# A graph network kernel: node-to-row map by indirect DMAs in place of one-hot matmuls, with new step orders in two stages

### What does this kernel compute?

```
edge_index = jnp.stack([src, dst])
h = jnp.maximum(_layernorm(x, axis=-1), 0.0)
x = x + _L0_gnn_ref(h, L0_gnn_Ws, L0_gnn_bs, edge_index, edge_type_5)     # 5 relations, mean per destination
h = jnp.maximum(_layernorm(x, axis=-1), 0.0)
x = x + _L1_gnn_ref(h, edge_index, edge_type_16, ...)                     # two layers:
    # m = (x @ W[et])[src] / count(et, dst);  x = lrelu(layernorm(segment_sum(m, dst) + x @ root + bias))
```

### What was edited?

The map becomes an integer tensor in DRAM, node_row, one number for each of the 50,000 nodes. SyncE fills it with -1 at the start. In stage P GpSimd stores the row number of each destination into it, four indirect DMAs of 125 numbers a pass; the index is out of bounds for an edge that is not the last of its destination, and that number is not stored. In stage A GpSimd reads it for each source, four indirect DMAs of 125 numbers a pass, and copies what was found one pass later. The one-hot matrices, their matmuls, their transposes and the reductions go away, and so do the steps T and L1 to L4. Copies of indices ahead of the gathers move a pass earlier, the counts are saved by one copy and not by four, and ORDER_P and ORDER_A are new.

```diff
-        ORDER_P = steps_in("C0 X0 Z0 X1 C1 Z1 C2 Y0 Z2 C3 T0 X2 Y1 T1 Y2 T2 Z3 X3 Z4 T3 Z5 Y3 Y4 X4 X5 C4 Z6 Y5 "
-                           "X6 T4")
-        ORDER_A = steps_in("G0 E0 Z0 X0 Y0 L0 X1 L1 L2 E1 Z1 Z2 Y1 X2 Y2 Z3 G1 Y3 Z4 X3 E2 Y4 L3 E3 Z5 X4 G2 "
-                           "I0 X5 Z6 Y5 X6 L4 I1 G3 E4 Z0' Z1' L5 Z2' Y0' E5 X0' L6 G4 Z3' E6 X1' Y1' G5 X2' "
-                           "Z4' X3' Y2' G6 Y3' Z5' X4' L7 E7 G7 Y4' E8 X5' Y5' Z6' X6'")
+        ORDER_P = steps_in("Z2 C0 X0 Z0 Y0 X1 Z3 C1 Z1 Y1 C2 Y2 Y3 X2 C3 Z4 Y4 Z5 C4 X3 Y5 X4 Z6 X6 X5")
+        ORDER_A = steps_in("X0 Y0 Z0 E1 Z2 E0 Y1 Y2 Z1 G0 X2 E2 Z5 X4 X1 Z4 Z3 Y5 X0' Y3 X3 Y4 E3 G1 L0 X5 X6 "
+                           "I0 X1' E4 Z2' Z0' L6 L5 Z6 Y0' G3 E6 Z5' E5 G2 Z1' Z3' X2' G4 Y2' Y1' X4' G5 X3' Z4' "
+                           "G6 E7 Y3' Z6' X6' X5' Y5' E8 L7 I1 G7 Y4'")
...
+            sp.dma_start(node_row.rearrange("(p c) o -> p (c o)", p=P), no_row[:, :]).then_inc(tab_cleared, 16)
...
+            def next_indices(ap, i, q, n):
+                nc.gpsimd.tensor_copy(nowidx[:, q, 0:n], column(ap, i)).then_inc(now_ready, 1)
...
+            def next_rows(i, q):
+                if type(i) is not int or i > 1:
+                    pool.wait_ge(row_stored, 64 * (i - 1))
+                pool.wait_ge(dests_ready, 1)
+                nc.gpsimd.tensor_copy(nowrow[:, q, :], column(tidx, i)).then_inc(row_now, 1)
+
+            def store_rows(i, q):
+
+                copied = counted(pool, row_reg)
+                pool.wait_ge(tab_cleared, 16)
+                pool.wait_ge(row_now, copied)
+                for j in range(TG):
+                    pool.indirect_dma_start(
+                        out=node_row, out_offset=bass.IndirectOffsetOnAxis(ap=nowrow[:, q, j:j + 1], axis=0),
+                        in_=nowrow[:, q, TG + j:TG + j + 1], in_offset=None, bounds_check=N - 1, oob_is_err=False,
+                    ).then_inc(row_stored, 16)
+
+            def next_lookup(i, q):
+                if type(i) is not int or i > 1:
+                    pool.wait_ge(found_now, i - 1)
+                pool.wait_ge(idx_ready, 1)
+                nc.gpsimd.tensor_copy(nowsrc[:, q, :], column(gidx, i)[:, 0:TG]).then_inc(src_now, 1)
+
+            def look_up(i, q):
+
+                copied = counted(pool, look_reg)
+                pool.wait_ge(idx_split, 1)
+                pool.wait_ge(src_now, copied)
+                for j in range(TG):
+                    pool.indirect_dma_start(
+                        out=rowsrc[:, q, j:j + 1], out_offset=None, in_=node_row,
+                        in_offset=bass.IndirectOffsetOnAxis(ap=nowsrc[:, q, j:j + 1], axis=0),
+                    ).then_inc(looked[q], 16)
+
+            def save_found(i, k, q):
+                pool.wait_ge(looked[q], (k + 1) * 64)
+                nc.gpsimd.tensor_copy(found[:, bass.ds(i * TG, TG)], rowsrc[:, q, :]).then_inc(found_now, 1)
...
             def pass_p(i, k, q, four):
...
-                        nc.gpsimd.tensor_scalar(hot_hi[:, j, :], iota_lo[:, 0:2 * HIC],
-                                                metag[:, 2 * TG + j:2 * TG + j + 1], None,
-                                                ALU.is_equal).then_inc(tab_high, 1)
+                if not is_last(i):
+                    next_rows(i + 1, 1 - q)
+                store_rows(i, q)
 
             each_four(pool, pass_p, 4, 1)
+            pool.wait_ge(row_stored, 16 * TG * NG)
...
                     elif (kind, j) == ("L", 0):
...
-                            nc.gpsimd.tensor_scalar(hot_lo[:, 0, t_, :], iota_lo[:, :],
-                                                    metag[:, TG + t_:TG + t_ + 1], None, ALU.is_equal)
-                            t = nc.gpsimd.tensor_scalar(hot_hi[:, t_, :], iota_lo[:, 0:2 * HIC],
-                                                        metag[:, t_:t_ + 1], None, ALU.is_equal)
-                        t.then_inc(hot_ready, 1)
+                        if type(i) is not int or i > 0:
+                            save_found(i - 1, k - 1 + q, 1 - q)
+                        look_up(i, q)
+                        if not is_last(i):
+                            next_lookup(i + 1, 1 - q)
...
-                    elif kind == "T" and j > 0:
-                        pe.wait_ge(tab_hot, i * TG + j)
-                        pe.wait_ge(tab_high, i * TG + j)
-                        for v in range(2):
-                            for c in range(2):
-                                t = nc.tensor.matmul(table_bank(v, c), hot_hi[:, j - 1, c * HIC:(c + 1) * HIC],
-                                                     hot_lo[:, v, j - 1, :], start=False, stop=False)
-                        t.then_inc(tab_added, 1)
...
-                    elif (kind, j) == ("L", 3):
-
-                        pe.wait_ge(hot_saved, n)
-                        reuse(pe, looked_used, i)
-                        for t_ in range(TG):
-                            b = look_bank[t_ // 2][0:P, (t_ % 2) * LOB:(t_ % 2 + 1) * LOB]
-                            for c in range(2):
-                                for v in range(2):
-                                    t = nc.tensor.matmul(b, hot_hit[:, 2 * t_ + c, 0:P], node_tab[:, v, c, :],
-                                                         start=(c == 0 and v == 0), stop=(c == 1 and v == 1))
-                        t.then_inc(looked, 1)
...
-                        v.tensor_scalar(hot_lo[:, 0, j, :], iota_lo[:, :], c(3), c(4), ALU.is_equal, ALU.mult)
-                        v.tensor_scalar(hot_lo[:, 1, j, :], iota_lo[:, :], c(3), rowno[:, :],
-                                        ALU.is_equal, ALU.mult).then_inc(tab_hot, 1)
...
-                        v.tensor_copy(cnt_f[:, now], g[:, :, 0])
-                        v.tensor_copy(cnt_b[:, now], g[:, :, 1])
-                        v.tensor_copy(rdeg[:, now, :], g[:, :, 2:2 + BLK])
-                        v.tensor_copy(coef[:, now, :], g[:, :, 2 + BLK:2 + BLK + R1]).then_inc(cnt_saved, 1)
+                        v.tensor_copy(cnt_all[:, now, :], g[:, :, 0:2 + BLK + R1]).then_inc(cnt_saved, 1)
...
-                    elif (kind, j) == ("L", 4):
-                        dve.wait_ge(looked, n)
-                        for t_ in range(TG):
-                            t = v.tensor_tensor_reduce(
-                                junk[:, t_, :], look_bank[t_ // 2][0:P, (t_ % 2) * LOB:(t_ % 2 + 1) * LOB],
-                                hot_lo[:, 0, t_, :], 1.0, 0.0, ALU.mult, ALU.add, res[:, t_:t_ + 1])
```

More of the change, by code:

```diff
@@ L41 @@
 NI = N // GE
-LOB = 256
-HIC = 98
 BLK = 4
@@ L69, in gnn_kernel @@
         tab2 = dram("tab2", [2 * E, D])
+        node_row = dram("node_row", [N, 1], I32)
         x1_dram = dram("x1_dram", [E, D])
@@ L76, in gnn_kernel @@
         identb = sb("identb", [128, 128], BF16)
+        no_row = sb("no_row", [P, N // P], I32)
         anti = sb("anti", [128, 128])
@@ L109, in gnn_kernel @@
         rawf = sb("rawf", [NT, 3, P])
-        part = sb("part", [NT, 4, P], I32)
-        turn = sb("turn", [NT, 7, P])
+        turn = sb("turn", [NT, 3, P])
         lastf = sb("lastf", [NT, P])
@@ L114, in gnn_kernel @@
         sidx = sb("sidx", [P, NG, TG], I32)
[L115 to L118, removed]
+        tidx = sb("tidx", [P, NG, 2 * TG], I32)
         found = sb("found", [P, NT])
-        foundi = sb("foundi", [P, NT], I32)
+        nowrow = sb("nowrow", [P, 2, 2 * TG], I32)
+        nowsrc = sb("nowsrc", [P, 2, TG], I32)
+        rowsrc = sb("rowsrc", [P, 2, TG], I32)
         hit = sb("hit", [P, NT])
         slotf = sb("slotf", [P, NT])
[L123 to L128, removed]
         dstb = sb("dstb", [128, 2, GE + 1], I32)
@@ L138, in gnn_kernel @@
         flip = sb("flip", [NT, P])
+        cnt_all = sb("cnt_all", [P, NT, 2 + BLK + R1])
         cnt_f = sb("cnt_f", [P, NT])
@@ L204, in gnn_kernel @@
             sem("cnt_hot"), sem("cnt_run"), sem("cnt_prods"), sem("cnt_summed"), sem("cnt_saved"), sem("cnt_carry"))
-        cnt_flipped, flip_saved = sem("cnt_flipped"), sem("flip_saved")
+        bwd_ready, cnt_flipped, flip_saved = sem("bwd_ready"), sem("cnt_flipped"), sem("flip_saved")
         coef_now, coef_turned, coef_ready = sem("coef_now"), sem("coef_turned"), sem("coef_ready")
[L207 to L211, removed]
+        tab_cleared, row_now, row_stored = sem("tab_cleared"), sem("row_now"), sem("row_stored")
+        src_now, found_now = sem("src_now"), sem("found_now")
+        looked = [sem("looked0"), sem("looked1")]
+        slots_ready, dests_ready = sem("slots_ready"), sem("dests_ready")
         d_x = [sem(f"d_x{r}") for r in range(NX)]
@@ L513, in _ @@
             pool.reg_mov(out_reg, 0)
+            row_reg = pool.alloc_register("row_reg")
+            pool.reg_mov(row_reg, 0)
+            used_reg = [pool.alloc_register("used0"), pool.alloc_register("used1")]
+            for reg in used_reg:
+                pool.reg_mov(reg, 0)
```

(138 more changed lines are left out.)

36 lines of the change are left out of this document (4 added, 32 removed).

### Where does the old version spend its time?

One profiled execution on the slowest core, in us unless ns is written; L12 is line 12 of the kernel. 1 busy time (PEld: TensorE's weight loads), 2 busy tenths in 40 slices (PEclk: granted clock), 3 DMA queues, 4 the chain that ended last, 5 costly groups with the idle time before them and its releaser, 6 DMA issues.

```text
span 1773.8 us, 30370 instructions
## 1 busy us (share of the span) xinstructions
PE 1449.9 (82%) x7290; PEld 946.7 (53%) x7290; DVE 1384.7 (78%) x3962; ACT 973.0 (55%) x3726; POOL 976.7 (55%) x969
## 2 busy tenths in 40 slices
PE   2888887577787777777869999999995888888885
PEld 1777776467676666666735454554552333333332
DVE  6999999788998998888847887877873656656654
ACT  1666555389999999889935555555541111212111
POOL 7444444478888888888442322323303665665664
PEclk9878888688988998888879999999997999989998
DMA  3232322234544454444322323323322222222221
GB/s 100 68 88 87 86 84 83 70 114 153 157 155 155 153 159 154 153 146 152 126 75 86 98 85 90 98 83 97 97 66 65 51 67 64 54 65 63 61 58 39
DMA packets 176437, 173.26 MB, mean 98 GB/s; under 512 B 39072, under 2 KB 143886, under 8 KB 176384
## 3 DMA queue, kind: packets, MB, share of 16 engines
q1 hardware_dynamic: 136384, 140.78, 26.1%
q0 software_dynamic: 40000, 31.88, 7.2%
HBM read 95.95 MB, written 76.80 MB: 97 GB/s over the span
## 4 chain that ended last, share of the span: by engine, by line
PE 42%; DVE 23%; issue 11%; DMA 7%; ACT 5%; SPq 5%; POOL 4%; DVEq 1%; POOLq 0%; ACTq 0%
PE bank L1052 18%; PE bank L873 7%; PE bank L1055 5%; DMA xin<-in_x 4%; PE bank L878 3%; DVE st_d L1170 3%; PE bank L889 3%; PE bank L1018 3%; DMA gat<-tab,nowidx 3%; POOL out L678 2%; POOL gat L647 2%; SPq L441 2%; DVE nd L1191 2%; SPq L454 2%; ACT sq_d L712 2%
## 5 line engine op out<-in xcount | busy, mean ns | idle before, releaser
L1052 PE MATMUL bank<-scaled,wt 128*128 128x500 f32 x800 | 432.8, 635 | 15.9 <-DVE scaled L1432 15.8
L873 PE MATMUL bank<-ident,nd 125*128 125x125 f32 x1200 | 217.2, 314 | 155.8 <-DVE nd L1191 136.1
L1432 DVE TENSOR_TENSOR scaled<-fe,bank 128x500 f32<-128x500 f32 x400 | 259.6, 670 | 74.0 <-PE bank L1055 58.4
L574 POOL DMA_INDIRECT gat<-in_x,nowidx x200 | 260.3, 1302 | 82.5 <-issue 48.0
L647 POOL DMA_INDIRECT gat<-tab,nowidx x200 | 243.3, 1216 | 91.8 <-issue 46.9
L873 PEld LDWEIGHTS bank<-ident,nd 125*128 125x128 f32 x1200 | 154.7, 160 | 203.0 <-DVE nd L1191 121.8
L712 ACT ACTIVATE sq_d<-bank 125x128 bf16<-125x128 f32 x800 | 208.1, 273 | 93.9 <-PE bank L889 93.6
L721 ACT ACTIVATE nd<-xin,mv_d 125x128 f32<-125x128 f32 x400 | 164.1, 481 | 118.0 <-DVE mv_d L1186 117.9
L678 POOL DMA_INDIRECT out<-x1b,nowout x100 | 121.9, 1219 | 126.0 <-issue 126.0
L612 POOL TENSOR_SCALAR hot_hi<-iota_lo,metag 125x196 bf16<-125x196 f32 x100 | 104.3, 1048 | 149.6 <-PE bank L946 108.0
L733 ACT ACTIVATE fd<-bank,ln 128x500 f32<-128x500 f32 x200 | 151.9, 760 | 57.8 <-PE bank L873 56.2
(11 more groups left out here) (183 smaller groups left out, 2970.7 us busy)
## 6 DMA issues: line engine op xcount, KB each, us to landing
xin<-in_x SPq DMA_DIRECT2D x100, 250.0 KB
out<-outr SPq DMA_DIRECT2D x100, 250.0 KB
tab<-ne SPq DMA_DIRECT2D x50, 250.0 KB
tab<-ye SPq DMA_DIRECT2D x50, 250.0 KB
own_dram<-fo SPq DMA_DIRECT2D x50, 250.0 KB, 2.5
own<-own_dram SPq DMA_DIRECT2D x50, 250.0 KB, 6.0
dstb<-in_dst_ext SPq DMA_DIRECT2D x25, 250.5 KB, 3.9
et5b<-in_et SPq DMA_DIRECT2D x25, 250.0 KB, 8.5
```

The costliest lines, as they stand in the source:

```text
L574: pool.indirect_dma_start(out=gat[:, q, j, :], out_offset=None, in_=x, in_offset=bass.IndirectOffsetOnAxis(ap=nowidx[:, q, j:j + 1], axis= ...
L873: t = nc.tensor.transpose(b[:, j * P:(j + 1) * P], rows[:, j, :], ident[0:P, 0:P])
L1052: nc.tensor.matmul(E1[:, 0:GE], wt[:, l, 1 + b, :], scaled[:, b % NS, :], start=(b == 0), stop=(b == B1 - 1)).then_inc(m_mm, 1)
L1432: v.tensor_tensor(scaled[:, b % NS, :], fe[:, q, :], coef_bank[b % NQ][:, 0:GE], ALU.mult).then_inc(m_sc, 1)
```

### How long did it take before?

| | |
|---|---|
| median of 3 runs | 1780.12 us (1778.67 to 1788.69) |
| profiled execution, its own time | 1775.62 us |
| its span in the profile | 1773.8 us |
| busy: TensorE, VectorE, ScalarE, GpSimd | 1449.9, 1384.7, 973.0, 976.7 us |
| granted TensorE clock, mean | 0.9 of full speed |

### Did it help?

Run time went up by 4.6%.

The changed kernel takes 1865.72 us (median of 4 runs, 1862.3 to 1866.94) against 1782.26 us before in the same comparison: 1.0461 times as long, 95% interval 1.0426 to 1.0496. The profiled execution spans 1863.3 us, 89.5 us more than before.

The account below looks back on a forecast made before the run. VectorE was taken to bound the first stage and ScalarE the second, with GpSimd close to the second's bound. 1780 - 62 (first stage) - 35 (second stage) - 3 (handover) = 1680 us, range 1630 to 1730 us.

Parts of the forecast that it names:

- 3 us between them: Handover between the first and second stages: a gain of perhaps 3 us.
- One pass of stage P would fall from 11.3 to 8.8 us because VectorE bounds it and loses 3.8 us: First stage: VectorE's work falls from about 10.5 to 6.7 us a pass; 25 times 2.5, or 62 us, saved.
- the allowance for steps that depend on each other: First stage: a token's steps depend on each other, so 8.8 us a pass was expected and not 6.7.
- One pass of stage A would fall from 21.6 to 20.2 us because ScalarE's floor is 19.1 us: Second stage: ScalarE loses one copy of 0.99 us a pass; 25 times 1.4, or 35 us, saved.
- The new step orders cost nothing: First two stages: the sum holds no term for the new step orders.
- GpSimd's indirect DMAs would cost some 1.3 us each and fit: First stage: four stores, 5.2 us a pass; second: twelve DMAs, 15.5 us, about 19 with idle time, not passing the bound.
- The way to a slower end that was named: A four-byte indirect DMA holds GpSimd some 3 us: passes 12 and about 26 us, near 1880 us; slower 0.05.

### Why was the prediction wrong?

The forecast was 1680 us, from 62 us saved in the first stage (stage P), 35 us in the second (stage A) and 3 us between them. The kernel went from 1782.26 to 1865.72 us, 4.6% slower, 89.5 us longer in the traces: stage P gained 17.5 us and stage A lost 111.4 us.

The main cause is the new step order of stage A, for which the forecast had no term. With only that order put back to the one of before, and all else as changed, the kernel took 1762.16 us, 104 us less. What is wrong with the order is mostly where it puts the first steps of a dense item, X0 and X0', against the loads of their x rows (X0 and X0' are the statistics of the first and the second item of a pass). Those loads stand in SyncE's list behind stores that wait for steps of the edge part: one behind the store of the result of G7, almost the last step of a pass, the other behind three stores, two of which wait for G1, the sum into the edges' rows. In the trace each load took some 8 to 9 us and the issue of the stores ahead of it about 4 us, and the new order leaves 20 of 63 steps between G7 and the X0' that needs its load, where the old one left 49 of 67, or 45 of 63 without the lookup steps. VectorE waited 102.6 us for x rows between 400 and 930 us of the changed kernel, and 4.8 us between 400 and 880 us before. With the new order kept and only the loads moved earlier in SyncE's list, together with the output stores that go with them, the kernel took 1784.54 us, so 81 of the 104 us are the loads' place. What makes the other 23 us wasn't separated; in that run one load of a pass still stands behind three stores, and loads and the issues of two of these stores hold 70% of stage A's chain.

Step by step:

- *One pass of stage P would fall from 11.3 to 8.8 us because VectorE bounds it and loses 3.8 us.* VectorE did lose work (busy 77% and not 96% of the stretch from 60 to 300 us), but 2.7 us a pass (10.9 to 8.2 us) and not 3.8, and a pass still takes 10.67 us. This term was mis-sized: 17.5 us and not 62. What the allowance for steps that depend on each other left out is a loop: in the trace one pass follows the items' steps on TensorE and ScalarE for 11.1 us, at a granted clock of 0.72 in the stage. With both old orders a pass takes 10.35 us and another wait is on the chain, that for the counts' inputs, whose loads land 5.0 to 7.3 us after their issue from 150 to 220 us of that run.
- *One pass of stage A would fall from 21.6 to 20.2 us because ScalarE's floor is 19.1 us.* This step failed altogether, and not only through the new order. ScalarE's work came out near the forecast, at 18.9 us a pass with the table in DRAM and both old orders (its busy time before and the copy that goes make 18.8 us and not 19.1). But there a pass took 22.15 us, and 21.68 us before, with ScalarE at 85% and VectorE at 79% busy. Shares of 91% and 90% before were read as a bound. The chain of the kernel before already showed another one, a loop from X0 over G1 and the stores to the next x load and back to X0 in 21.3 us, as long as a pass; it is on the chain in about half of the passes. Five lines of it (start, us, what; st_d is X0, L454 and L441 are stores):

```profile
637.80 0.88 DVE st_d L1170 x4
...
644.27 2.76 SPq L454
647.28 3.58 SPq L441
651.17 7.75 DMA xin<-in_x
...
659.10 0.88 DVE st_d L1170 x4
```

Taking work off VectorE and ScalarE doesn't shorten the load and the issues in it. Which loop holds the old order at 22 us after the change is left open: its chain runs through VectorE, TensorE and ScalarE steps, shows no wait for x rows, and has a wait of VectorE for a square root on ScalarE that grew from 9.9 to 61.7 us between 420 and 840 us.

- *The new step orders cost nothing.* The prediction took them as given and priced only the work removed. That is the step that turned a gain into a loss: stage A's order cost 104 us. The table in DRAM by itself, with both old orders, took 1757.09 us against 1780.17 us before in its own comparison, 0.9874 times (0.9836 to 0.9913).
- *GpSimd's indirect DMAs would cost some 1.3 us each and fit.* Right: 1.33 us each, four a pass, and without the lookups the changed kernel still took 1860.39 us. The way to a slower end that was named, 3 us for each such DMA, gave 1880 us (its 26 us a pass in stage A make some 1890 us), near the measured time by chance; its mechanism isn't there.
- *TensorE's clock* wasn't in the sum. It fell in stage A from 0.90 to 0.77. With both old orders it was 0.80, and idle matmuls of the removed size brought it to 0.89 with a pass of 22.02 us, next to none shorter. That doesn't show that the clock is free: the idle work takes TensorE's time as well, and in that run the loads of x rows were back on the chain (18% of stage A's). For the new order this wasn't tried.

The Trainium skill's page "DMA: Bandwidth & Descriptors" (Queues, rings and completion order) says that each DMA engine takes the descriptors of one ring in ring order. The run that moved the loads earlier in SyncE's one list (1784.54 us and not 1865.72 us) fits this but doesn't test it, since a later place in the list is also a later issue; how long a load takes with nothing ahead of it no run here isolates.

### What carries over to other kernels?

A step order is tuned against the transfers too: when steps move, count how many lie between the step that frees a buffer (or the store ahead of the load in the queue's list) and the step that reads the refilled buffer, and compare that with the load's time to land. A busy share of 90% isn't a bound by itself while the chain shows a loop through a load and its issue that is as long as the pass; price a change by that loop. When a change joins a new mechanism with a new order, run each alone: here one was worth -1.3% and the other +6%.

### What did the runs show of the hardware?

- A GpSimd indirect DMA of 125 four-byte numbers costs GpSimd as much as one of 125 rows of 512 bytes: 1333 and 1327 ns beside 1255 ns on average; from 400 to 930 us the lookups landed after 4.9 us (median), the row gathers after 5.7 us. The Trainium skill's page "DMA: Bandwidth & Descriptors" (Specifications) says that transfers under 512 bytes make the DMA engine read, modify and write. No run here shows a time that this cost.
- Issues by SyncE are not free behind other transfers. From 420 to 840 us the 250 KB store of x1e took 0.4 to 0.6 us to issue in the changed kernel, with one store just ahead of it, and 4.2 to 6.3 us in the run with the loads moved, with a load and two stores just ahead of it. In the changed kernel the third of three stores in a row took 3.1 to 3.8 us, so such stores ahead of a load delay it even before it is issued.
- With less work on TensorE its granted clock was lower (0.80 and not 0.90 in stage A with the old order), and work whose results nobody reads raised it again to 0.89.
